# More of the upper-half copies ahead of the middle stage's loads, and the splits of the last stage spread anew

**Profiler page.** One profiled execution on the slowest core, in us unless ns is written; L12 is line 12 of the kernel. 1 busy time (PEld: TensorE's weight loads), 2 busy tenths in 40 slices (PEclk: granted clock), 3 DMA queues, 4 the chain that ended last, 5 costly groups with the idle time before them and its releaser, 6 DMA issues.

```text
span 395.9 us, 6408 instructions; the slowest of 8 cores (389.1 to 395.9 us)
## 1 busy us (share of the span) xinstructions
PE 353.6 (89%) x2267; PEld 238.3 (60%) x2267; DVE 284.2 (72%) x527; ACT 210.9 (53%) x288; POOL 160.3 (41%) x328
## 2 busy tenths in 40 slices
PE   8999999999998998977998899993999999999710
PEld 3997656987776665533554455562566777568610
DVE  3777465656998999959765878998698887774200
ACT  1123958775373348859999147775255445443200
POOL 1766678637465558950000210411353443321120
PEclk9999999999999999996999999998799999999855
DMA  7999999999974957995750028092728999999973
GB/s 167 320 325 329 327 323 337 334 325 326 344 231 104 283 106 173 205 273 165 242 181 0 0 99 207 35 286 94 187 101 199 257 245 232 223 203 201 194 208 121
DMA packets 16960, 84.24 MB, mean 213 GB/s; under 512 B 2208, under 2 KB 4896, under 8 KB 16160
## 3 DMA queue, kind: packets, MB, share of 16 engines
q1 hardware_dynamic: 16928, 83.83, 76.2%
HBM read 66.00 MB, written 34.59 MB: 254 GB/s over the span
## 4 chain that ended last, share of the span: by engine, by line
PE 47%; DVE 23%; ACT 12%; issue 7%; DMA 4%; POOL 2%; ACTq 0%; POOLq 0%; DVEq 0%
PE psum L1433 23%; PE psum L1497 19%; ACT junk L895 7%; DVE store L1285 5%; DMA big<-xs 4%; DVE bn L1012 3%; DVE big L1278 2%; DVE store L1217 2%; DVE store L1261 2%; DVE big L1287 2%; DVE store L1020 1%; ACT store L928 1%; DVE junk L1259 1%; PE psum L1541 1%; PE psum L1367 1%
## 5 line engine op out<-in xcount | busy, mean ns | idle before, releaser
L1497 PE MATMUL psum<-store,wparts 128*128 128x448 f16 (+39 forms) x795 | 88.7, 261 | 9.0 <-DVE big L1278 6.7
L1497 PEld LDWEIGHTS psum<-store,wparts 128*128 128x128 f16 x795 | 59.4, 99 | 31.4 <-issue 11.9
L1020 DVE TENSOR_TENSOR store<-psum,store 128x640 f32<-128x640 f32 (+10 forms) x38 | 31.7, 837 | 26.4 <-ACT store L859 26.4
L859 ACT ACTIVATE store<-psum 128x320 f32<-128x320 f32 (+10 forms) x38 | 16.7, 438 | 63.9 <-PE psum L1433 62.7
L870 ACT ACTIVATE junk<-big,sc 128x2047 bf16<-128x2047 f32 (+1 forms) x26 | 49.4, 1901 | 1.0 <-DMA big<-xu 0.5
L1433 PE MATMUL psum<-store,edge_parts 128*128 128x320 f32 (+36 forms) x174 | 48.7, 405 | 0.3 <-PE psum L1367 0.3
L1317 PE MATMUL psum<-store,wparts 128*128 128x472 f16 (+10 forms) x264 | 48.7, 336 | 0.0
L1012 DVE BATCH_NORM_STATS2 bn<-store 128x6 f32<-128x512 f32 (+4 forms) x88 | 44.9, 565 | 5.3 <-DMA store<-xl 5.1
L1433 PE MATMUL psum<-store,bands 128*128 128x320 f32 (+36 forms) x174 | 48.1, 403 | 0.0
L842 POOL TENSOR_TENSOR big<-big,fix 128x8 f32<-128x8 f32 (+2 forms) x54 | 24.9, 460 | 49.7 <-DVE big L1278 46.9
L958 ACT ACTIVATE big<-psum,sc 128x352 f32<-128x352 f32 (+13 forms) x30 | 22.2, 744 | 38.1 <-PE psum L1497 32.5
(11 more groups left out here) (230 smaller groups left out, 553.9 us busy)
## 6 DMA issues: line engine op xcount, KB each, us to landing
out_u<-xu SPq DMA_DIRECT2D x16, 1023.5 KB, 13.6
big<-xu SPq DMA_DIRECT2D x15, 1023.5 KB, 27.4
store<-xl SPq DMA_DIRECT2D x2, 1032.0 KB, 17.2
store<-xl SPq DMA_DIRECT2D x2, 968.0 KB, 29.4
store<-xl SPq DMA_DIRECT2D x2, 904.0 KB, 30.4
out_l<-big SPq DMA_DIRECT2D x2, 896.0 KB, 5.5
store<-xl SPq DMA_DIRECT2D x2, 840.0 KB, 29.0
big<-xs SPq DMA_DIRECT2D x2, 832.0 KB, 5.9
```

The costliest lines, as they stand in the source:

```text
L1020: V.tensor_tensor(y, part_both(n), y[:, 1:2].broadcast_to([P, 2, y.shape[-1]]), ALU.add).then_inc(s_raw, 1)
L1497: ins = T.matmul(out[r][:, t:t + cnt, k0:], wt, src[:, :, k0:], start=r not in started, stop=last_of[r] == j)
```

**Timings so far.**

- Time, median of 3 runs: 397.52 us (397.21 to 398.86)
- The profiled execution: its time, its span: 397.74 us, 395.9 us (slowest core, number 6)
- Spans of the 8 cores: 389.1 to 395.9 us
- Granted TensorE clock, mean of each core: 0.955 to 0.970
- Busy share PE, DVE, ACT, POOL: 89%, 72%, 53%, 41%
- Chain that ended last: PE, DVE, ACT, issue, DMA: 47%, 23%, 12%, 7%, 4%
- The DMA queue's packets, as a share of 16 engines' span: 76.2%
- `big<-xs` on the chain: 3.7% of the span

**Computes.**

```python
def _L0_conv_ref(x, weight):                 # depthwise, 16 channels, 6x11 taps, 2048x2048
    causal_mask = jnp.tril(jnp.ones((H, W), dtype=bool))
    xm = jnp.where(causal_mask, x, 0)
    y = jax.lax.conv_general_dilated(xm, weight[:, None, :, :], window_strides=(1, 1),
        padding=((5, R - 1 - 5), (5, S - 1 - 5)), feature_group_count=C, ...)
    return jnp.where(causal_mask, y, 0)
def _gn(v, G=8, eps=1e-5):                   # mean and variance over groups of two channels
    ...
    return ((g - m) / jnp.sqrt(s + eps)).reshape(v.shape)

x = x + _L0_conv_ref(_gn(x), L0_conv_weight)
x = x + _L1_conv_ref(_gn(x), L1_conv_weight)
return x
```

**Patch.** The number of copies issued between the middle stage's ring loads goes from four to nine: three (were two) ahead of the first load that reuses ring space, which is load 12, and then one ahead of load 13, one of 14, two of 15, one of 17 and one of 18 (were one of 13 and one of 15). The other seven (were twelve) go with the stores of the last stage, one behind each of the steps 0 to 6 (were behind every odd step from 1 to 23). The splits follow steps 0 to 4 as 2, 2, 1, 1, 1 (were 2, 2, 2, 2, 1), and then one follows each of steps 5 to 24 (were 5 to 22).

```diff
-SPLITS_IN = [2, 2, 2, 2, 1] + [1] * 18
+SPLITS_IN = [2, 2, 1, 1, 1] + [1] * 20
...
-UPPER_FIRST, UPPER_B = 2, 4
+UPPER_FIRST, UPPER_B = 3, 9
...
             for k in range(NE):
                 if XS_AFTER[k] >= 0 and n_upper < UPPER_B:
-                    for _ in range(UPPER_FIRST if n_upper == 0 else k % 2):
+                    for _ in range(UPPER_FIRST if n_upper == 0 else k % 2 + k % 4 // 2):
                         store_upper(n_upper)
                         n_upper += 1
                 load_xs(k)
...
-                if n_upper < NUP and s % 2 == 1:
+                if n_upper < NUP:
                     store_upper(n_upper)
                     n_upper += 1
```

**Forecast.** The prediction took the middle stage's fixed-order waits for xs pieces, and the last stage's full VectorE and queue drain, as bounds. 12 - 12 - 7 is 7 us less: 391 us, range 385.5 to 398.5.

**After the run.** New time over old: 1.0109, so slower.

| | before | after |
|---|---|---|
| Time, median | 397.37 us (396.15 to 398.86, 4 runs) | 402.07 us (401.43 to 402.96, 4 runs) |
| Ratio to before | | 1.0109 (1.0082 to 1.0136) |
| Span of the slowest core | 395.9 us (core 6) | 400.5 us (core 4) |
| First ring load issued | 121.9 | 121.9 |
| Second statistics' sum on VectorE (end of the middle stage) | 220.0 | 241.1 |

The kernel became 1.1% slower. By the slowest cores the parts are: middle stage 21.1 us longer, last stage's work 2.4 us shorter, drain 14.2 us shorter; together 4.6 us, the difference of the spans.

What follows compares the result with a forecast made beforehand.

Steps and rivals of the forecast that it cites:

- the middle stage's term: Middle stage: added copies ahead of xs loads delay VectorE's mixes and all behind them; 12 us longer (9 to 17).
- the third copy ahead of load 12: Middle stage, first wrap: it falls into the idle queue before 149 us and costs nothing.
- the two added ahead of loads 14 and 15: Middle stage: copies ahead of the 157.6 us piece cost 8 us at about 4 us each, up to 13.
- the two ahead of loads 17 and 18: Middle stage: partly hidden, since ScalarE squares some chunks later than they are mixed; 2 us added.
- The drain: End of last stage: five copies fewer, none after step 6, cut 16 us of queue draining to about 4; 12 saved.
- The new splits: Last stage, around 260 to 280 us: two splits fewer on full VectorE give PE back 6 to 8 us.
- The way to the other side: Copies of 6 us or more, passed on whole: middle stage 20 us longer, splits give 4; 402 us; slower had 0.17.

**Why the prediction was wrong.**

The forecast was 391 us, from three terms: a middle stage 12 us longer, a drain 12 us shorter, and 7 us back from the new splits. Measured were 402.07 us against 397.37, a ratio of 1.0109 (1.0082 to 1.0136).

**The main cause: the place of five copies, ahead of loads that the middle stage waits for.** All transfers go through one queue. A load that stands behind copies comes late, VectorE mixes late, and ScalarE, TensorE and the second statistics come late with it. From the first load of `xs` to the sum of the second statistics, which ends the middle stage, the changed kernel needs 118.9 us (median of the cores), the kernel before 97.0: 21.9 us more. With the same nine copies, but the five added ones issued behind the last `xs` load, it is 97.4 us and the kernel takes 382.18 us, at 0.9636 (0.9593 to 0.9679) of the time before. That is 20 us below the changed kernel for the same bytes (19 us by the ratios). In the kernel before the queue moved nothing between the last `xs` load's landing and the first store, from about 208 to 228 us, so behind the last load there was room. That descriptors on a DMA engine are consumed in ring order stands in the Trainium skill, "DMA: Bandwidth & Descriptors", section "Queues, rings and completion order"; this trace agrees, since load 15, issued at 158.1 us behind three copies more than before, landed after 28.3 us, where it had taken 14.6.

**The failed step: the middle stage's term, 12 us forecast and 21.9 measured.** The mechanism was named rightly: copies ahead of the `xs` loads delay the mixes. Three sizes of it were off. The time to the second sum splits into 3.9 us for the third copy ahead of load 12 (put at nothing), 13.2 us for the two added ahead of loads 14 and 15 (put at 8, up to 13) and 4.8 us for the two ahead of loads 17 and 18 (put at 2); together 21.9 us.

- A copy was taken at about 4 us, or up to 6.5. On the slowest core two copies back to back landed 5.1 us apart in the kernel before (3.9 to 5.1 on the eight cores), and the two added ahead of loads 14 and 15 made the mix of load 15 come 11.8 us later (15.4 us with all three copies ahead of it, less 3.6 with the one ahead of load 12 alone), 5.9 each. The 4 us came from a median landing time of two transfers, which lies between the two; the last of them landed after 18.7 us, not 16.5. The Trainium skill, "HBM Reference", section "Specifications (TRN2)", gives an effective 358 GB/s for a core; a copy of 1.05 MB reads and writes 2.1 MB, so an estimate by that page is 5.9 us. The 5.9 us at load 15 agree with it; the second of the two copies back to back, at 5.1 us, was faster.
- The third copy ahead of load 12 was taken as free, in the queue's idle gap before 149 us. By the same misreading that gap looked over 4 us long and was 1 us: the second copy landed at 147.5 us and load 12 was issued at 148.7. With this copy added alone, load 15 was mixed 3.6 us later.
- The two copies ahead of loads 17 and 18 were taken as hidden but for 2 us, since ScalarE squares some chunks later than they are mixed. With these two moved behind the last `xs` load the second sum came 4.8 us earlier. VectorE waited 6.19 us for load 18 in the changed kernel.

**The drain: right.** 12 us less were forecast, 13.6 measured (15.6 to 2.0 us). Seven copies with the first seven steps leave the queue a third busy from 340 us on, and it is done 2 us after the last correction. With the same seven copies behind every odd step up to 13 the drain is also 2.0 us.

**The new splits: right as a mechanism, too large, and lost in this kernel.** 7 us were forecast from TensorE's stall behind VectorE's splits. The new splits alone, in the kernel before, do shorten the last stage by 4.5 us and the time to 391.59 us (0.9874). In the changed kernel the last stage is only 2.6 us shorter, and with the old splits put back it is as long (155.6 us for 155.4). The gain went into a new wait: with a copy behind each of the steps 0 to 6 the queue is full, the store issued at 308.2 us lands 14.9 us later, and ScalarE waits 5.5 us for its buffer, TensorE with it. With the seven copies behind the odd steps 1 to 13 instead, this wait left the chain, the last stage took 150.5 us, 4.9 less, and the kernel 398.13 us. The prediction held the queue of the last stage for relieved as a whole and did not ask what it does in the steps that now have every copy.

**The way to the other side was the right one.** The prediction gave it as copies of 6 us or more, passed on whole, with 20 us in the middle stage and 4 from the splits, and a time of 402 us. That is nearly what happened, though the splits' 4 us are luck: the last stage's 2.6 us are there with the old splits too. It deserved more than 17%: the chain of the kernel before already held one of these loads for 14.6 us, with VectorE idle behind it for 4.9 us.

The difference adds up by the slowest core of each profile: 21.1 us (middle stage), less 2.4 (last stage's work), less 14.2 (drain), is 4.6 us, and the spans are 395.9 and 400.5 us. Not tried was another combination: five copies behind the last ring load and the last seven on odd steps.

**What to carry to other kernels.**

In this kernel filler traffic on a shared queue belonged behind the last load that somebody waits for, where the queue was then idle, and not ahead of it: the same five copies cost 20 us in one place and nothing that shows in the other. Before counting on an idle gap in a queue, take the landing of the last transfer in front of it, not the median of a group. Spread filler so that each stretch keeps room for the stores whose buffers are reused soon; emptying the end of a queue can fill its beginning.

**What the runs showed of the hardware.**

A copy of 1 MB from DRAM to DRAM took 5.1 us behind another on the slowest core and about 5.9 us between loads, with all 8 cores at it. Where three were issued in a row, in the changed kernel at 128 us, the third landed 12.3 us behind the first, 6.2 us a copy. That is more than the bytes moved once suggest: in the first stage the loads of the kernel before ran at 320 to 344 GB/s, where 1 MB is about 3.2 us. The granted TensorE clock fell with the late loads: in the changed kernel TensorE did nothing from 180 to 190 us and the clock was 0.50 there, its level of 1.2 GHz, and still 0.51 from 190 to 200 us, where the kernel before had 0.69 and 1.00. No run tells what this added by itself; ring loads, not TensorE, stand on the chain there. The changed kernel in these two stretches, then the kernel before:

```profile
180.00:190.00 10.00, 0.00 (x0) 0.00 (x0) 3.59 (x5) 1.79 (x1) 0.00 (x0) 0.50 0.93 217
190.00:200.00 10.00, 5.09 (x13) 1.86 (x14) 6.44 (x11) 9.03 (x14) 0.00 (x0) 0.51 0.85 169
...
180.00:190.00 10.00, 9.19 (x34) 3.98 (x35) 9.71 (x15) 9.65 (x14) 0.00 (x0) 0.69 0.56 199
190.00:200.00 10.00, 10.00 (x57) 5.34 (x56) 7.16 (x10) 9.66 (x11) 0.00 (x0) 1.00 0.62 187
```
